# Expert rows: accumulate by DMA onto the stored shared output, in place of two scattered copies added at the end

### Which function is being tuned?

```python
# xf: 4096 tokens x 128; w: zero but for the two chosen experts of each token
up = jnp.einsum('th,ehi->tei', xf, up_w) + up_b
hact = jax.nn.gelu(up, approximate=False)
eo = jnp.einsum('tei,eih->teh', hact, down_w) + down_b
combined = jnp.einsum('teh,te->th', eo * 0.1, w)
shared = (jax.nn.gelu(xf @ sw_up + sb_up, approximate=False) @ sw_down + sb_down) * 0.1
out = (shared + combined).reshape(b, s, h)
out = out / (jnp.max(jnp.abs(out), axis=-1, keepdims=True) + 1e-06)
...
x = x + gb * out
```

### What was edited?

The results buffer has one row for each token. ScalarE stores `acc` there, in eight DMAs, before the expert tiles start. Each expert tile adds its rows to it: the two indirect DMAs get `compute_op=ALU.add`, and a tile's pair waits until the pair of the tile before has landed, as two tiles can hold the same token. At the end one row per token is loaded into `acc`; GpSimd multiplies by the gate, and VectorE reduces, inverts, and normalises and adds the residual in one pass per 128 tokens. The gate times 0.1 is made once, ahead of the tiles.

```diff
-    result_dram = nc.dram_tensor("routed_results", [2 * B * T, D], F32).ap()
+    result_dram = nc.dram_tensor("routed_results", [B * T, D], F32).ap()
...
             for c in range(NC):
-                for r in range(2):
-                    sp.dma_start(routed[:, r, 4 * c:4 * c + 4, :], res[:, r, 4 * c:4 * c + 4, :])\
-                      .then_inc(results_loaded[c], 16)
+                sp.dma_start(acc[:, 4 * c:4 * c + 4, :], res[:, 4 * c:4 * c + 4, :]).then_inc(results_loaded[c], 16)
...
             def send(j, k, peeled):
 
                 pool.wait_ge(slot_weighted, SCHUNK * j + k + 1 + 2)
+                if k > 0:
+                    pool.wait_ge(results_sent[k - 1], 16 * ST * (j + 1))
+                elif not isinstance(j, int) or j > 0:
+                    pool.wait_ge(results_sent[SCHUNK - 1], 16 * ST * j)
                 pool.sem_inc(waited_pool, 1)
                 for t in range(ST):
                     pool.indirect_dma_start(
                         result_dram, bass.IndirectOffsetOnAxis(ap=slot_rows[:, k, t, DEST_COL:DEST_COL + 1].bitcast(U32),
                                                                axis=0),
-                        slot_out[:, k, t, :], None, bounds_check=2 * B * T - 1, oob_is_err=False)\
+                        slot_out[:, k, t, :], None, bounds_check=B * T - 1, oob_is_err=False, compute_op=ALU.add)\
                         .then_inc(results_sent[k], 16)
 
+            pool.wait_ge(acc_stored, 16 * NC)
             slot_tiles(pool, send)
 
-            for m in range(NC + 2):
-                if m < NC:
-                    pool.wait_ge(results_loaded[m], 32)
-                    a = acc[:, 4 * m:4 * m + 4, :]
-                    pool.tensor_tensor(a, a, routed[:, 0, 4 * m:4 * m + 4, :], ALU.add).then_inc(rank0_added, 1)
-                if m >= 2:
-                    pool.wait_ge(gated, m - 1)
-                    pool.tensor_tensor(fin[:, m - 2, :, :], fin[:, m - 2, :, :], x_sb[:, 4 * m - 8:4 * m - 4, :],
-                                       ALU.add).then_inc(fin_done, 1)
+            pool.wait_ge(gate_scaled, 1)
+            for m in range(NC):
+                pool.wait_ge(results_loaded[m], 16)
+                pool.tensor_tensor(fin[:, m, :, :], acc[:, 4 * m:4 * m + 4, :],
+                                   gate_tenth[:, m // 2:m // 2 + 1, :].broadcast_to([P, 4, D]), ALU.mult)\
+                    .then_inc(gated, 1)
...
+            def store_acc(c):
+                act.wait_ge(acc_started, c + 1)
+                act.dma_start(res[:, 4 * c:4 * c + 4, :], acc[:, 4 * c:4 * c + 4, :]).then_inc(acc_stored, 16)
...
-            for m in range(NC):
-                act.wait_ge(inverted, m + 1)
-                for t in range(4):
-                    ins = act.activation(fin[:, m, t, :], acc[:, 4 * m + t, :], ACT.Copy,
-                                         scale=amax_inv[:, m % 2, t:t + 1])
-                ins.then_inc(normalised, 1)
...
             for m in range(NC + 1):
                 if m < NC:
-                    dve.wait_ge(rank0_added, m + 1)
-                    dve.tensor_tensor(sums, sums, routed[:, 1, 4 * m:4 * m + 4, :], ALU.add).then_inc(fin_step, 1)
...
+                    dve.tensor_reduce(amax[:, cc, :], acc[:, 4 * m:4 * m + 4, :], AX.X, ALU.max,
+                                      apply_absolute_value=True).then_inc(fin_step, 1)
...
                 if m >= 1:
...
-                    dve.scalar_tensor_tensor(out=fin[:, m - 1, :, :], in0=fin[:, m - 1, :, :], scalar=0.1,
-                                             in1=gates[:, 1, (m - 1) // 2:(m - 1) // 2 + 1, :].broadcast_to([P, 4, D]),
-                                             op0=ALU.mult, op1=ALU.mult).then_inc(gated, 1)
+                    for t in range(4):
+                        n = 4 * (m - 1) + t
+                        ins = dve.scalar_tensor_tensor(out=fin[:, m - 1, t, :], in0=fin[:, m - 1, t, :],
+                                                       scalar=amax_inv[:, cc, t:t + 1], in1=x_sb[:, n, :],
+                                                       op0=ALU.mult, op1=ALU.add)
+                    ins.then_inc(fin_done, 1)
```

More of the change, by code:

```diff
@@ L394, in adaln_block @@
         h2rows = qk[:, 0:rows_end].rearrange("p (n r d) -> p n r d", n=NT, r=2)
-        routed = qk[:, 0:2 * NT * D].rearrange("p (r n d) -> p r n d", r=2, n=NT)
         at = rows_end + E * I
@@ L417, in adaln_block @@
         amax_inv = rs2
+        gate_tenth = obg
         dw = v_all[:, :, :].rearrange("p (e c) h -> p e c h", e=E)
@@ L509, in adaln_block @@
         acc_started = sem("acc_started")
+        acc_stored = sem("acc_stored")
         prefilled = sem("prefilled")
@@ L537, in adaln_block @@
         results_loaded = [sem(f"results_loaded{c}") for c in range(NC)]
-        rank0_added = sem("rank0_added")
         fin_step = sem("fin_step")
         inverted = sem("inverted")
-        normalised = sem("normalised")
+        gate_scaled = sem("gate_scaled")
         gated = sem("gated")
@@ L688, in _ @@
                 sp.dma_start(dw[:, e, :, :], down_w[e, :, :].rearrange("(c p) h -> p c h", p=P)).then_inc(ffn_loaded, 16)
+            res = result_dram.rearrange("(n p) d -> p n d", p=P)
             sp.wait_ge(rows_sent, 16 * 2 * NT)
@@ L704, in _ @@
                 sp.wait_ge(results_sent[k], 16 * ST * ((NS + SCHUNK - 1 - k) // SCHUNK))
-            res = result_dram.rearrange("(r n p) d -> p r n d", r=2, p=P)
             for c in range(NC):
-                for r in range(2):
-                    sp.dma_start(routed[:, r, 4 * c:4 * c + 4, :], res[:, r, 4 * c:4 * c + 4, :])\
-                      .then_inc(results_loaded[c], 16)
+                sp.dma_start(acc[:, 4 * c:4 * c + 4, :], res[:, 4 * c:4 * c + 4, :]).then_inc(results_loaded[c], 16)
             for m in range(NC):
@@ L864, in _ @@
                 pool.tensor_tensor(rs2[:, c, :], rs2[:, c, :], mhalf[:, :], ALU.pow).then_inc(last_rstd, 1)
-            pool.iota(h2rows[:, :, :, DEST_COL].bitcast(U32), pattern=[[P, NT], [B * T, 2]], base=0,
+            pool.iota(h2rows[:, :, :, DEST_COL].bitcast(U32), pattern=[[P, NT], [0, 2]], base=0,
                       channel_multiplier=1).then_inc(dest_made, 1)
@@ L1037, in _ @@
                 act.activation(wT[:, c % 2, :], ps[c % 2][0:NE, :], ACT.Copy).then_inc(wt_copied, 1)
+                if c >= 1:
+                    store_acc(c - 1)
+            store_acc(NC - 1)
             def take(j, k):
@@ L1646, in copy_down @@
                                 dw[:, bass.ds(e, 1), :, :].rearrange("p n c h -> p (n c h)")).then_inc(down_copied, 1)
+            dve.wait_ge(y_fetched, 4 * B - 2)
+            dve.tensor_scalar(gate_tenth[:, :, :], gates[:, 1, :, :], 0.1, None, ALU.mult).then_inc(gate_scaled, 1)
             dve.wait_ge(table_done, 1)
@@ L1681, in _ @@
                     cc = m % 2
-                    sums = acc[:, 4 * m:4 * m + 4, :]
-                    dve.wait_ge(rank0_added, m + 1)
-                    dve.tensor_tensor(sums, sums, routed[:, 1, 4 * m:4 * m + 4, :], ALU.add).then_inc(fin_step, 1)
[L1685 to L1688, removed]
+                    dve.wait_ge(results_loaded[m], 16)
+                    dve.tensor_reduce(amax[:, cc, :], acc[:, 4 * m:4 * m + 4, :], AX.X, ALU.max,
+                                      apply_absolute_value=True).then_inc(fin_step, 1)
+                    dve.wait_ge(fin_step, 2 * m + 1)
                     dve.tensor_scalar(amax[:, cc, :], amax[:, cc, :], 0.1, 1e-6, ALU.mult, ALU.add).then_inc(fin_step, 1)
[L1690 to L1693, removed]
                 if m >= 1:
                     cc = (m - 1) % 2
-                    dve.wait_ge(normalised, m)
-                    dve.scalar_tensor_tensor(out=fin[:, m - 1, :, :], in0=fin[:, m - 1, :, :], scalar=0.1,
-                                             in1=gates[:, 1, (m - 1) // 2:(m - 1) // 2 + 1, :].broadcast_to([P, 4, D]),
-                                             op0=ALU.mult, op1=ALU.mult).then_inc(gated, 1)
+                    dve.wait_ge(gated, m)
+                    dve.wait_ge(inverted, m)
+                    for t in range(4):
[4 more added lines that the diff above has]
+                    ins.then_inc(fin_done, 1)
+                if m < NC:
+                    dve.wait_ge(fin_step, 2 * m + 2)
+                    dve.reciprocal(amax_inv[:, m % 2, :], amax[:, m % 2, :]).then_inc(inverted, 1)
 def kernel(**inputs):
```

### What does the profiler show before the change?

The page is one execution under the profiler, slowest core; times in us unless marked ns, Lnnn a source line. Parts: engine busy times, 40 slices in busy tenths (PEclk is TensorE's granted clock), DMA queues, the critical chain, the costliest instruction groups (busy, mean ns, idle before and its releaser), DMA issues.

```text
span 944.9 us, 17782 instructions
## 1 busy us (share of the span) xinstructions
PE 797.1 (84%) x5518; PEld 472.1 (50%) x5518; DVE 556.7 (59%) x1212; ACT 486.6 (51%) x1010; POOL 372.3 (39%) x500
## 2 busy tenths in 40 slices
PE   4649999898999997999999999887997299999900
PEld 4423444343444543444544434334775199999900
DVE  3269877687777876777877867039202044444446
ACT  0301666665676563776565657743542155555512
POOL 2200343213235254235255442120677445555555
PEclk9855899999999997999999999897996599999955
DMA  5161321621001301001401000050111212222162
GB/s 103 51 173 50 114 86 53 177 79 52 19 18 48 121 23 53 19 18 44 126 22 51 3 2 1 2 177 25 40 54 55 68 47 73 67 68 69 43 190 77
DMA packets 59889, 60.41 MB, mean 64 GB/s; under 512 B 9441, under 2 KB 53996, under 8 KB 57379
## 3 DMA queue, kind: packets, MB, share of 16 engines
q1 hardware_dynamic: 52866, 49.84, 18.5%
q0 software_dynamic: 4544, 8.47, 2.8%
q10 hardware_dynamic: 2400, 1.11, 0.6%
HBM read 36.87 MB, written 22.95 MB: 63 GB/s over the span
## 4 chain that ended last, share of the span: by engine, by line
PE 62%; POOL 9%; DVE 9%; issue 7%; ACT 5%; DMA 5%; SPq 1%; ACTq 0%; POOLq 0%; DVEq 0%
PE bank L1195 15%; PE bank L1128 13%; PE bank L1179 10%; PE bank L1328 7%; PE bank L1345 7%; POOL routed_rows L879 6%; ACT probs L961 4%; PE bank L1131 2%; DMA QK<-qk_parts 2%; DVE rowmax L1451 2%; PE bank L1205 1%; PE bank L1103 1%; DMA probs<-in_kb 1%; DVE QK L1697 1%; PE bank L1320 1%
## 5 line engine op out<-in xcount | busy, mean ns | idle before, releaser
L1451 DVE TENSOR_REDUCE rowmax<-bank 128x1 f32<-128x512 f32 (+3 forms) x608 | 363.0, 656 | 119.8 <-PE bank L1131 81.9
L961 ACT ACTIVATE probs<-bank 128x512 f32<-128x512 f32 (+1 forms) x608 | 301.2, 596 | 138.2 <-PE bank L1179 136.7
L1128 PE MATMUL bank<-QK 72*128 72x512 bf16 (+3 forms) x768 | 230.0, 350 | 14.9 <-DMA QK<-qk_parts 14.7
L1179 PE MATMUL bank<-QK 75*128 75x512 bf16 (+3 forms) x768 | 210.6, 338 | 17.7 <-ACT probs L961 10.9
L1195 PE MATMUL bank<-probs,vg 128*32 128x512 f32 (+3 forms) x1536 | 154.7, 520 | 1.1 <-POOL probs L835 1.1
L835 POOL TENSOR_SCALAR_AFFINE_SELECT probs<-probs 128x512 f32<-128x512 f32 x128 | 80.1, 635 | 162.1 <-ACT probs L961 152.0
L1128 PEld LDWEIGHTS bank<-QK 72*128 72x128 bf16 x768 | 74.2, 101 | 121.3 <-DVE rowmax L1451 50.9
L1179 PEld LDWEIGHTS bank<-QK 75*128 75x128 bf16 x768 | 71.8, 100 | 98.5 <-ACT probs L961 59.0
L887 POOL DMA_INDIRECT routed_results<-QK x78 | 76.7, 983 | 79.8 <-DVE QK L1668 66.6
L1131 PE MATMUL bank<-maskb,identb 128*128 128x128 bf16 x512 | 104.6, 232 | 0.0
L879 POOL DMA_INDIRECT routed_rows<-QK,row_at x64 | 61.7, 964 | 46.1 <-DVE QK L1524 26.9
(11 more groups left out here) (187 smaller groups left out, 777.4 us busy)
## 6 DMA issues: line engine op xcount, KB each, us to landing
QK<-qk_parts SPq DMA_DIRECT2D x96, 192.0 KB
qk_parts<-parts SPq DMA_DIRECT2D x16, 384.0 KB, 2.6
routed_rows<-empty_row SPq DMA_DIRECT2D x13, 390.0 KB, 4.9
QK<-routed_rows SPq DMA_DIRECT2D x39, 130.0 KB, 2.2
QK<-routed_results SPq DMA_DIRECT2D x16, 256.0 KB, 5.1
QK<-in_up_w SPq DMA_DIRECT2D x1, 2048.0 KB, 9.6
v_all<-in_down_w SPq DMA_DIRECT2D x8, 256.0 KB, 6.4
out<-QK SPq DMA_DIRECT2D x8, 256.0 KB, 2.3
```

The source lines that it names most:

```text
L961: act.activation(pr4[:, u % PR, h:h + pack(w), 0:w], exp_bank[XBANK[nx][0]][:, 0:w * pack(w)].rearrange("p (h t) -> p h t", h=pack(w)), AC ...
L1128: m = mm(bank[:, w * n:w * n + w], QS4[0:KA, q % NG, h0 + n, P * i:P * i + P], KS4[0:KA, q % NG, h0 + n, c0:c0 + w], start=True, stop=not ...
L1179: m = mm(exp_bank[bank][:, w * n:w * n + w], KS4[0:KB, q, h + n, P * j:P * j + P], QS4[0:KB, q, h + n, t0:t0 + w], start=True, stop=True)
L1451: dve.tensor_reduce(rowmax[:, q % 2, h0:h0 + nh, i, c0 // CH], row_bank[RBANK[NR * (q % NG) + f][0]][:, 0:w * nh].rearrange("p (h s) -> p ...
```

### What were the times without the change?

| what | us |
|---|---|
| median of the timed runs | 952.75 |
| the profiled execution | 946.68 |
| its span | 944.9 |
| TensorE busy in the span | 797.1 (84%) |
| TensorE busy from 820 to 860 us, in the expert tiles | 40.00 of 40.00 |
| GpSimd busy in the same 40 us | 21.62 |
| granted TensorE clock in the same 40 us, of full speed | 1.00 |
| TensorE busy from 900 to 945 us, the final stage | 0.00 |

### Did it help?

Slower: a run takes 7.3% more time than it did.

The changed kernel takes 1022.8 us, the median of 4 runs (1017.58 to 1027.59), beside 952.34 us for the kernel before: a ratio of 1.0729, 95% interval 1.0666 to 1.0793. It is 7.3% slower. An execution that took over 1.5% more than the fastest of its kernel is left out of the ratios; of all those told of here that is one, of the kernel with the wait and plain writes. The profiled execution took 1017.58 us, with a span of 1015.8 us.

A forecast was written before the change was run, and what follows sets the result against it. The prediction took TensorE to set the pace before the change, at 3.7 us a tile, and a longer serial chain after it: 952.75 + 29 (chain) + 31 (accumulation) - 9 (final stage) = 1004 us, 8 times in 10 between 973 and 1050.

The forecast's parts named there:

- one tile's serial chain: Expert tiles' sends: wake-up 0.85, first send to second 1.29, landing 2.3, together 4.4 us against TensorE's 3.7; +29 us.
- a ring of six buffers: Expert tiles: the buffers can't hide a chain that is longer than TensorE's 3.7 us in every tile.
- The forecast's strongest way to a time that is not slower: Expert tiles: next send 0.3 us after landing, adding free, 3.7 us hidden under TensorE; 944 us; no chance of its own.
- The term for the accumulation: Expert tiles' sends: reading the old row before writing, estimated at 0.8 us a tile between nothing and 2.2; +31 us.
- the one for the final stage: After the tiles: half the load and several passes go away, 2.7 us a piece, earlier first piece; -9 us.

### Why was the prediction right in its direction and its range, and low in its middle?

The main cause of the slowdown is the wait for the landing of the tile before, which puts the whole duration of an accumulating send on the path; neither the wait nor the accumulation alone makes the loss. From the first send to the issue of the final load the kernel took 143.9 us before the change and 231.9 us after it, 88.0 us more. With the wait and plain writes it took 175.4 us, with the accumulation and no wait 147.2 us. The accumulation costs 3.3 us where sends overlap, and 56.5 us where they don't.

- The forecast said that one tile's serial chain (wake-up 0.85 us, first send to second 1.29, landing 2.3, together 4.4 us) would be longer than TensorE's 3.7 us a tile, that a ring of six buffers couldn't hide that, and that 39 tiles would lose 29 us by it. This held. With the wait and plain writes the pairs came every 4.38 us, and the 39 tiles took 31.5 us more (175.4 - 143.9) in the profiled execution. That was the longest of four, with four pairs that came late; by the median of the other three the wait alone cost 26.4 us (962.0 beside 935.6 us with neither the wait nor the accumulation).
- The forecast took 0.8 us a tile for the accumulation, 31 us in all, as an estimate between nothing and a load's 2.2 us, for the reading of the old row. This term was mis-sized: it measured 56.5 us (231.9 - 175.4), 1.45 us a tile, which lies within those bounds. The step that failed was to count the reading alone. The instruction on GpSimd also got longer, from 0.98 to 1.56 us, and in a serial chain that counts twice, once ahead of the second send (1.29 to 1.86 us) and once in the time to landing (2.3 to 3.3 us). With 0.57 + 1.0 us a full tile has 1.57 us more; the last tiles, with next to nothing to write (3 GB/s from 962 to 986 us), have less. How much of the longer landing is the reading, no run shows.
- The forecast gave the final stage 9 us less, at 2.7 us a piece. It gave 13.1 us (40.5 to 27.4 us from the issue of the load to the end); the later pieces start every 1.91 us (reductions at 1004.12 and 1006.03 us), as four passes on VectorE take 1.14 us together once GpSimd has done its multiplications. With neither the wait nor the accumulation the kernel took 935.6 us beside 947.44 before, a ratio of 0.9867 with an interval from 0.9803 to 0.9931, so this gain is there, and it was lost more than six times over in the tiles.
- The forecast's strongest way to a time that is not slower was that a landed DMA would let GpSimd go on after 0.3 us and that adding would cost nothing. Neither was so: with the wait and plain writes 3.09 us passed from a second send's start to the next pair, 0.8 us more than the landing's 2.3, and with the accumulation the chain had 5.9 us.

The sum of the forecast was 952.75 + 29 + 31 - 9 = 1004 us in a range of 973 to 1050, and the kernel took 1022.8 us. By what the profiles measured it is +31.5 + 56.5 - 13.1 = +74.9 us, and 4.0 us less in the profiled execution, where the tiles began earlier. The term for the accumulation was 25.5 us low; the one for the final stage, 4.1 us short, took a small part of that back.

TensorE's granted clock, which fell to 0.89 of full speed in the stretch where it waits, does not explain the loss: of the idle time in front of the sends only 1.5 us was ended by results that came late from VectorE, so a faster TensorE would hardly have moved them.

The Trainium skill, DMA: Bandwidth & Descriptors, in "Anatomy of one DMA", puts the fixed cost of a DMA from GpSimd at some 2.0 us and calls it completion latency for the most part. The trace agrees on the size for a plain send, with 2.1 us at least and 2.3 in the middle; of these 2.3 us, however, 0.98 is the instruction on GpSimd itself, and of the 3.3 us of an accumulating send 1.56, and there the measurement decides.

The Trainium skill, DMA: Bandwidth & Descriptors, in "Rules for kernel authors", says that an accumulating DMA reads its destination and writes it later, and that another access to the same bytes has to wait for its semaphore. That is why the changed kernel, in which two tiles can hold the same token, has the wait. No run here let two additions meet in one row.

### What carries over to other kernels?

Before you put a wait between DMAs that used to overlap, add up the serial chain, wake-up, sends and landing, and hold it against what the bounding engine takes for one item; a ring of buffers hides a late item but not a longer period. When the DMA also gets another operation, its instruction on the issuing engine may change with it, and in the serial chain each send counts. A shorter ending is worth its own microseconds once, a longer period as many times as there are items: here 13 us stood against 39 times 2.3.

### What did the runs show of the hardware that was not expected?

- An indirect DMA of 128 rows with an addition took 1.56 us on GpSimd where the plain write took 0.98 us, and 3.3 us to land where the plain one took 2.3 us. The queue's packets in the whole kernel rose with it, from 4,544 to 13,280, at 8.47 and 8.48 MB. Whether the packets are what makes the instruction longer was not tried.
- A tile costs its chain even when it has next to nothing to write: in the changed kernel the last pairs started at 972.94, 978.32 and 983.72 us, 5.4 us apart, while the DMA engines moved 3 GB/s (from 962 to 986 us).
- TensorE's granted clock in the tiles was 0.99 before the change, 0.97 with the wait and plain writes (busy 146.0 of 175.4 us), and 0.89 with the wait and the accumulation (162.5 of 231.9 us), each a mean over the stretch, between the levels of 1.2 and 2.4 GHz. Its busy time rose from 138.1 to 162.5 us for the same 968 products and transposes.
- In the changed kernel's final stage the four passes of a piece on VectorE took 5.28 us for the first piece, 2.21 us for the second, and 1.14 us for each of the others; the slow ones fell while GpSimd's eight multiplications ran, from 991.22 to about 1001 us. What made them slow, no run tells.
